# A new prologue for a gated cross-attention and FFN block: weights loaded in place, tested with sums on TensorE, rounded by two engines

## The diff under test

Only blocks 0 and 1 have new step tables (`PROLOGUE` and the new `FIRST`); the other blocks keep `ORDER`. The weights go straight into the place of `W` (`W_loaded` is the same memory), four chunks by ScalarE's queue at the start and seven by SyncE's (steps `c.k`), with no staging buffer. VectorE's test of a chunk is one `tensor_scalar` with one source, which turns each low half into a float16 number; TensorE sums these over all partitions (steps `U.k`, four products of 512 columns for a chunk), and VectorE reads the sum once at the end. After the test, ScalarE rounds the even chunks and GpSimd the odd ones in place (steps `r.k`). The attention weights come in three transfers instead of one, the first queries are placed by ScalarE's queue, TensorE does six products on constants at the start, and the order of the steps of blocks 0 and 1 is another. In the tables `m`, `s`, `e` and `p` are steps of the softmax (VectorE, ScalarE, GpSimd), `S` the scores, `T` the transposes of the probabilities, `PV` the product with the values; a plus marks the next block.

```diff
@@ -32,12 +32,13 @@
 
 
 PROLOGUE = steps("""
-    Q.0 k q.0 q.1 W.0 st i.0 W.1 v K Q.1 e.0 i.1 V W.2 S.0 kw qw e.1 S.1 W.3 kr.0 i.2 S.2 S.3 Q.0+ s.0 m.0 p.0 qr.0
-    lr p.1 s.1 m.1 R.0 T.0 rx s.2 K+ m.2 W.4 s.3 p.2 q.0+ S.4 W.5 i.3 i.4 e.2 W.6 PV.0 R.1 T.1 s.4 m.3 S.5 qr.1 m.4
-    p.3 s.5 lc+ i.5 W.7 kr.1 m.5 s.6 i.6 Q.1+ p.4 PV.1 p.5 S.6 i.7 nm.0 m.6 nh.0 T.2 nm.1 S.7 T.3 lt+ p.6 s.7 PV.2
-    e.3 R.2 lx+ PV.3 T.4 k+ qw+ T.5 PV.4 qr.0+ p.7 PV.5 T.6 e.4 e.5 R.3 m.7 To.0 q.1+ nh.1 O.0 e.6 st+ R.4 W.8 R.5
-    nh.2 V+ W.9 W.10 to.0 PV.6 T.7 F.0 e.7 o.0 S.0+ PV.7 To.1 R.6 F.1 nh.3 kw+ R.7 nm.2 s.0+ kr.0+ n2.0 O.1 nm.3
-    X2.0 X2.1 v+ m.0+ to.1 i.0+ o.1 x2.0 kr.1+ n2.1 rx+ S.1+ lr+ x2.1 s.1+ e.0+ qr.1+ m.1+
+    q.0 q.1 qw k K W.0 W.1 W.2 qr.0 kw Q.0 Q.1 st qr.1 U.0 U.1 v kr.0 s.0 m.0 c.4 kr.1 s.1 r.0 r.1 V m.1 i.0 S.0 s.2
+    i.1 S.1 r.2 S.2 S.3 e.0 lt+ lc+ lx+ s.3 e.1 p.0 e.2 i.2 p.1 m.2 U.2 S.4 T.0 i.3 c.5 p.2 R.0 m.3 Q.0+ T.1 K+ i.4
+    W.3 PV.0 p.3 S.5 s.4 q.0+ lr c.6 r.3 m.4 i.5 c.7 W.4 R.1 p.4 s.5 PV.1 T.2 e.3 Q.1+ k+ T.3 m.5 S.6 c.8 e.4 q.1+
+    S.7 U.3 i.6 rx PV.2 qw+ U.4 R.2 p.5 T.4 PV.3 U.5 nm.0 T.5 To.0 PV.4 e.5 qr.0+ PV.5 R.3 i.7 s.6 R.4 e.6 r.4 s.7
+    p.6 kw+ T.6 nm.1 U.6 O.0 nh.0 m.6 U.7 R.5 c.9 kr.0+ W.5 r.5 c.10 m.7 to.0 qr.1+ PV.6 T.7 p.7 e.7 nh.1 kr.1+ V+
+    W.6 PV.7 R.6 R.7 W.7 r.6 nh.2 st+ o.0 nm.2 W.8 U.8 W.9 nh.3 r.7 To.1 n2.0 S.0+ nm.3 v+ to.1 W.10 r.8 O.1 U.9
+    X2.0 U.10 r.9 S.1+ o.1 s.0+ n2.1 r.10 F rx+ X2.1 x2.0 x2.1 i.0+ m.0+ B
 """)
 ORDER = steps("""
     L1.0 i.1 S.2 L1.1 L1.2 s.2 Q.0+ g.0 p.0 L1.3 l.0 lt+ L1.4 a1.0 a1.1 lc+ S.3 S.4 f.0 e.1 p.1 a1.2 l.1 L1.5 lx+
@@ -51,6 +52,18 @@
     kr.1+ X2.0 to.1 sy o.1 s.0+ n2.1 w3.3 a3.7 m.0+ x2.0 qr.0+ qr.1+ i.0+ X2.1 x2.1 rx+ e.0+ L4.2 y.0 z.0 z.1
     L4.3 s.1+ m.1+ lr+
 """)
+FIRST = steps("""
+    L1.0 i.1 L1.1 S.2 S.3 p.0 l.0 L1.2 Q.0+ s.1 lr L1.3 m.1 g.0 L1.4 s.2 e.0 lt+ a1.0 p.1 a1.1 e.1 a1.2 l.1 lx+ lc+
+    D.0 S.4 L1.5 f.0 h.0 l.2 g.1 L1.6 S.5 l.3 h.1 l.4 D.1 l.5 l.6 l.7 a1.3 f.1 g.2 a1.4 i.2 L1.7 i.3 f.2 h.2 i.4 g.3
+    f.3 g.4 p.2 K+ w2.0 h.3 s.3 PV.0 PV.1 f.4 i.5 g.5 f.5 a1.5 L2.0 kw+ L2.1 g.6 L2.2 f.6 g.7 h.4 L2.3 f.7 L2.4 L2.5
+    a1.6 q.0+ S.6 S.7 m.2 L2.6 L2.7 p.3 Q.1+ m.3 h.5 w2.1 D.2 D.3 a1.7 PV.2 PV.3 s.4 h.6 m.4 L3.0 L3.1 b2.0 k+ h.7
+    e.2 nh.0 s.5 w2.2 e.3 L3.2 e.4 a2.0 To.0 a2.1 a2.2 e.5 b2.1 a2.3 a2.4 p.4 m.5 b2.2 b2.3 L3.3 w2.3 b2.4 s.6 s.7
+    PV.4 b2.5 w2.4 w2.5 b2.6 w2.6 b2.7 w2.7 a2.5 a2.6 PV.5 O.0 m.6 m.7 i.6 L3.4 L3.5 nh.1 p.5 kr.0+ D.4 b3.0 nm.0
+    nm.1 a2.7 q.1+ st+ b3.1 b3.2 e.6 L3.6 nh.2 PV.6 to.0 PV.7 o.0 V+ b3.3 w3.0 i.7 To.1 w3.1 e.7 D.5 mv b3.4 L3.7
+    a3.0 a3.1 b3.5 a3.2 nh.3 qw+ O.1 L4.0 S.0+ D.6 b3.6 L4.1 p.6 a3.3 p.7 S.1+ nm.2 n2.0 nm.3 w3.2 a3.4 a3.5 v+ D.7
+    b3.7 a3.6 kr.1+ X2.0 to.1 sy o.1 s.0+ n2.1 w3.3 a3.7 m.0+ x2.0 qr.0+ qr.1+ i.0+ X2.1 x2.1 rx+ e.0+ y L4.2 z.0
+    z.1 L4.3 s.1+ m.1+ lr+
+""")
...
-    STAGES = 3
+    FIRST_CHUNKS, TEST_SLOTS, STAGES = 4, 2, 3
+    ACT_CHUNKS, POOL_CHUNKS = range(0, CHUNKS, 2), range(1, CHUNKS, 2)
     assert CHUNKS * CHUNK == W_COLS and CHUNKS == sum(step[0] == "W" for step in PROLOGUE)
+    WARM_UPS = 6
+    LOW_ONES = 0x4000
+    ALL_EXACT = 2.0 * P * CHUNKS * CHUNK // BANK
...
 
+        with nc.sbuf_tensor("W_loaded", [P, W_COLS], F32) as W_loaded:
+            pass
...
@@ -253,7 +278,9 @@
 
 
         def table(n):
-            return PROLOGUE if isinstance(n, int) and n == 0 else ORDER
+            if isinstance(n, int) and n < 2:
+                return FIRST if n else PROLOGUE
+            return ORDER
...
-                    if kind in ("qr", "kr") and here:
+                    if kind in ("qr", "kr") and here and not (kind == "qr" and isinstance(blk, int) and blk == 0):
                         place_parts(blk, kind, k)
+                    if kind == "c" and weights:
+                        at = k * CHUNK
+                        sp.dma_start(W_loaded[:, at:at + CHUNK], w_all[:, at:at + CHUNK])\
+                            .then_inc(chunk_in[k], 16)
                     if kind == "D" and here and not (isinstance(blk, int) and blk == 0):
                         transpose_probs(blk, k)
...
 
-            load_xT(0)
-            sp.dma_start(aw[:].rearrange("p w k e -> p (w k e)"), attn_w[:, :]).then_inc(attn_w_in, 16)
+            sp.dma_start(wq.rearrange("p k e -> p (k e)"), attn_w[:, 0:KE * E]).then_inc(wq_in, 16)
             load_c(0)
             load_x(0)
+            sp.dma_start(aw[:, 2:4].rearrange("p w k e -> p (w k e)"), attn_w[:, 2 * KE * E:]).then_inc(wvo_in, 16)
...
 
-            def body(n, ffn_on=True, attn=True, next_head=True):
+            def body(n, ffn_on=True, attn=True, next_head=True, weights=False):
                 j = n - 1
                 for kind, k, ahead in table(n):
                     blk = n + ahead
                     here = next_head if ahead else attn
+                    if kind == "r" and weights and k in POOL_CHUNKS:
+                        pool.wait_ge(chunk_tested, k + 1)
+                        pool.tensor_copy(W[:, k * CHUNK:(k + 1) * CHUNK], W_loaded[:, k * CHUNK:(k + 1) * CHUNK])\
+                            .then_inc(pool_rounded, 1)
                     if kind == "l" and ffn_on:
...
 
-                        dve.wait_ge(chunk_in[k % STAGES], 16 * (k // STAGES + 1))
-                        wait(dve, chunk_tested, k)
-                        w_bits = wnat[:, k % STAGES].bitcast(I32)
-                        if k == 0:
-                            dve.tensor_scalar(wlow[:], w_bits, LOW_BITS, None, ALU.bitwise_and)\
-                                .then_inc(chunk_tested, 1)
-                        else:
-                            dve.scalar_tensor_tensor(wlow[:], w_bits, LOW_BITS, wlow[:], ALU.bitwise_and,
-                                                     ALU.bitwise_or).then_inc(chunk_tested, 1)
-                    if kind == "F" and weights and k == 0:
-                        dve.wait_ge(chunk_tested, CHUNKS)
-                        dve.tensor_reduce(low_all[:], wlow[:], AX_X, ALU.max).then_inc(flag_steps, 1)
+                        dve.wait_ge(chunk_in[k], 16)
+                        wait(dve, chunk_summed, k + 1 - TEST_SLOTS)
+                        dve.tensor_scalar(wlow[:, k % TEST_SLOTS], W_loaded[:, k * CHUNK:(k + 1) * CHUNK].bitcast(I32),
+                                          LOW_BITS, LOW_ONES, ALU.bitwise_and, ALU.bitwise_or)\
+                            .then_inc(chunk_tested, 1)
+                    if kind == "F" and weights:
+                        dve.wait_ge(chunk_summed, CHUNKS)
+                        dve.tensor_reduce(low_max[:], ffn[0][0:1, :], AX_X, ALU.max).then_inc(flag_steps, 1)
                         dve.wait_ge(flag_steps, 1)
-                        dve.tensor_scalar(inexact[:], low_all[:], 1.0, None, ALU.min).then_inc(flag_steps, 1)
-                    if kind == "F" and weights and k == 1:
-                        dve.wait_ge(flag_sum, 1)
-                        dve.tensor_copy(flag[:], ffn[0][0:1, 0:1]).then_inc(flag_ready, 1)
+                        dve.tensor_scalar(low_over[:], low_max[:], ALL_EXACT, 512.0, ALU.subtract, ALU.mult)\
+                            .then_inc(flag_steps, 1)
+                        dve.wait_ge(flag_steps, 2)
+                        dve.tensor_scalar(low_over[:], low_over[:], 1.0, None, ALU.min).then_inc(flag_steps, 1)
+                        dve.wait_ge(flag_steps, 3)
+                        dve.tensor_copy(flag[:], low_over[:]).then_inc(flag_ready, 1)
                     if kind == "st" and here:
                         head_stats(blk)
                     if kind == "st" and isinstance(blk, int) and blk == 0:
...
         def _(act):
-            def load_chunk(i):
-
-                if i >= STAGES:
-                    act.wait_ge(chunk_rounded, i - STAGES + 1)
-                    act.wait_ge(chunk_tested, i - STAGES + 1)
-                at = i * CHUNK
-                act.dma_start(wnat[:, i % STAGES], w_all[:, at:at + CHUNK]).then_inc(chunk_in[i % STAGES], 16)
-
+            act.dma_start(wk.rearrange("p k e -> p (k e)"), attn_w[:, KE * E:2 * KE * E]).then_inc(wk_in, 16)
+            act.dma_start(xT[:], xT_in[0]).then_inc(xT_loaded, 16)
             act.dma_start(gates_in[:], gains.partition_broadcast(P)).then_inc(gates_loaded, 16)
+            for i in range(FIRST_CHUNKS):
+                act.dma_start(W_loaded[:, i * CHUNK:(i + 1) * CHUNK], w_all[:, i * CHUNK:(i + 1) * CHUNK])\
+                    .then_inc(chunk_in[i], 16)
             act.dma_start(cols[:].rearrange("p a m -> p (a m)"), scale_cols[:, :]).then_inc(scales_in, 16)
             act.dma_start(bo_tg[:], bo.rearrange("(a n) -> a n", a=1).partition_broadcast(P)).then_inc(scales_in, 16)
             act.dma_start(s3_tg[:], w3s.rearrange("(a n) -> a n", a=1).partition_broadcast(P)).then_inc(scales_in, 16)
-            for i in range(STAGES):
-                load_chunk(i)
             act.wait_ge(gates_loaded, 16)
```

(111 more changed lines are left out.)

## What the kernel has to compute

```python
x = x + jnp.tanh(g_xattn[0]) * xattn(_layernorm(x), ctx_1024, ctx_1024, Wq, Wk, Wv, Wo, bo)
x = x + jnp.tanh(g_ffn[0]) * ffn(_layernorm(x), ...)
# xattn: scores = qh @ kh.T / sqrt(16), causal mask, softmax, att @ vh, concat @ Wo.T + bo
# ffn, with _tlin(x, w, s) = einsum('bsi,oi->bso', x, w) * s
h = silu(_tlin(x, w1_w, w1_s)) * _tlin(x, w2_w, w2_s)   # 256 -> 1024
h = gelu(_tlin(h, h1_w, h1_s), approximate=False)       # 1024 -> 1024
h = gelu(_tlin(h, h2_w, h2_s), approximate=False)       # 1024 -> 1024
return _tlin(h, w3_w, w3_s)                             # 1024 -> 256
```

## The kernel as it stood

| | us |
|---|---|
| three runs | 1783.09, 1783.31, 1780.82 (median 1783.09) |
| profiled execution, its own time | 1782.42 |
| its span in the profile | 1780.2 |
| first scores of block 0 | start at 32.16 |
| first FFN matrix product in the chain of waits | starts at 85.47 |
| TensorE busy in the stretch 85.5 to 137.5 | 52.00 of 52.00 |
| TensorE busy in the stretch 347 to 400 | 52.80 of 53.00 |
| TensorE busy, whole span | 1717.8 (96%) |
| VectorE, ScalarE, GpSimd busy, whole span | 1316.9, 1313.5, 1093.8 |

### Profiler output for the unedited kernel

How to read it: one execution, slowest core, us unless ns; L and a number is a source line. 1 busy time by engine, 2 the same in 40 slices (tenths; PEclk the granted TensorE clock), 3 DMA queues, 4 the chain that set the end, 5 groups by cost and what they waited for, 6 DMA issues and landing times.

```text
span 1780.2 us, 39563 instructions
## 1 busy us (share of the span) xinstructions
PE 1717.8 (96%) x11078; PEld 1473.0 (83%) x11078; DVE 1316.9 (74%) x2771; ACT 1313.5 (74%) x3022; POOL 1093.8 (61%) x1647
## 2 busy tenths in 40 slices
PE   4599999999999999999999999999999999999998
PEld 3488888888888888888888888888888888888886
DVE  4877777777777777777777777777777777777764
ACT  3677777777777778777778777777777778777774
POOL 3567556567656567656667656656755656765652
PEclk7699999999999999999999999999999999999999
DMA  8544444544444544444544444554444444444420
GB/s 291 198 115 119 124 136 136 141 120 116 124 130 136 141 129 113 118 133 132 147 132 114 114 133 133 143 142 112 120 125 136 136 141 117 118 121 132 118 60 7
DMA packets 362523, 229.29 MB, mean 129 GB/s; under 512 B 274688, under 2 KB 332288, under 8 KB 360960
## 3 DMA queue, kind: packets, MB, share of 16 engines
q1 hardware_dynamic: 360336, 217.14, 43.9%
q10 hardware_dynamic: 2160, 11.81, 1.7%
HBM read 113.53 MB, written 41.94 MB: 87 GB/s over the span
## 4 chain that ended last, share of the span: by engine, by line
PE 87%; issue 3%; DVE 3%; ACT 1%; POOL 1%; DVEq 0%; POOLq 0%; ACTq 0%
PE ffn L983 68%; PE work L923 12%; PE pv L974 3%; PE s_bank L958 2%; PE work L1063 2%; DVE x L737 1%; DVE x2n L751 1%; DVE stats L740 1%; ACT probs L823 0%; DVE moments L743 0%; POOL hb L515 0%; DVEq L252 0%; DVE full L653 0%; POOL ha L510 0%; ACT L840 0%
## 5 line engine op out<-in xcount | busy, mean ns | idle before, releaser
L983 PE MATMUL ffn<-hb,W 128*128 128x512 f32 x2048 | 504.4, 399 | 1.4 <-POOL hb L515 1.3
L660 DVE TENSOR_REDUCE full<-ffn 128x256 f32<-128x512 f32 x512 | 349.4, 687 | 180.9 <-PE ffn L983 176.5
L983 PE MATMUL ffn<-ha,W 128*128 128x512 f32 x2048 | 479.8, 391 | 1.2 <-POOL ha L510 1.2
L983 PEld LDWEIGHTS ffn<-ha,W 128*128 128x128 f32 x2048 | 378.2, 188 | 80.6 <-POOL ha L510 2.4
L983 PEld LDWEIGHTS ffn<-hb,W 128*128 128x128 f32 x2048 | 375.2, 188 | 82.2 <-POOL hb L515 8.6
L823 ACT ACTIVATE probs<-probs,exp_bias 128x128 f32<-128x128 f32 x1024 | 320.9, 390 | 42.9 <-POOL exp_bias L478 41.8
L470 POOL TENSOR_TENSOR p_parts<-probs,p_parts 128x512 f16<-128x512 f32 x256 | 298.5, 1166 | 20.5
L983 PE MATMUL ffn<-x2T_hi,W 128*128 128x256 f32 x1024 | 257.7, 288 | 1.2 <-DVE full L653 0.6
L515 POOL TENSOR_TENSOR hb<-full,hb 128x256 fp32r<-128x256 f32 x256 | 187.4, 737 | 113.1 <-ACT full L841 105.3
L983 PE MATMUL ffn<-x2T_lo,W 128*128 128x256 f32 x1024 | 254.2, 284 | 0.0
L841 ACT ACTIVATE full<-full,cols 128x256 f32<-128x256 f32 x512 | 253.0, 494 | 0.0
(11 more groups left out here) (86 smaller groups left out, 2438.9 us busy)
## 6 DMA issues: line engine op xcount, KB each, us to landing
k<-k_saved SPq DMA_DIRECT2D x256, 128.0 KB, 2.7
q<-q_saved SPq DMA_DIRECT2D x256, 128.0 KB, 2.7
k_saved<-k_parts SPq DMA_DIRECT2D x32, 512.0 KB, 2.9
q_saved<-q_parts SPq DMA_DIRECT2D x32, 512.0 KB, 2.9
wnat<-in_ffn_w ACTq DMA_DIRECT2D x11, 1024.0 KB, 6.4
xT<-in_x_T SPq DMA_DIRECT2D x32, 256.0 KB, 3.2
cT<-in_ctx_T SPq DMA_DIRECT2D x32, 256.0 KB, 3.3
x_in<-in_x SPq DMA_DIRECT2D x32, 256.0 KB, 3.6
```

The lines of the kernel that those rows point to most:

```text
L660: dve.tensor_reduce(full[:, m % 4], src[:].rearrange("p (a t) -> p t a", a=2), AX_X, ALU.add).then_inc(done, 1)
L983: return pe.matmul(dst, w, h, **flags)
```

## Timing with the edit

New time over old: 0.9985, so close to no change.

| us | before | after |
|---|---|---|
| median of all runs (16 each, side by side) | 1780.58 (1777.26 to 1783.31) | 1777.98 (1775.37 to 1779.75) |
| profiled execution, its own time | 1782.42 | 1777.76 |
| its span | 1780.2 | 1775.9 |
| first scores of block 0 start | 32.16 | 30.78 |
| first FFN product starts | 85.47 | 78.78 |

The ratio is 0.9985, with a 95% interval of 0.9978 to 0.9992: faster, but by 2.6 us in the medians (0.15%) and not by 17. The profiled execution of before lies 1.8 us above the median of its runs, so the two profiles differ by more (4.3 us of span) than the medians.

What follows compares the result with a forecast made beforehand. A chain, with no engine full, bounds the prologue, DMA its floor; TensorE bounds the rest. 11 + 7 is 18 us, about 17 after GpSimd and the DMA floor: first FFN product 85.5 to 68, time 1766 us, range 1755 to 1776.

Steps and rivals of the forecast that it cites:

- The start of the scores: Block 0's prologue: early Wq and first queries placed from ScalarE's queue start the scores at 21 us instead of 32, 11 earlier.
- early Wq: Prologue start: Wq loaded by itself, since the first product waited until 8.0 us for all attention weights; part of the 11 us.
- second queue: Queries' return, holding TensorE 11.1 us: first queries placed from ScalarE's queue; part of the 11 us.
- GpSimd's roundings: Five chunks, some 3.4 us each, together 17 us, added to the engine that also splits the probabilities.
- VectorE's tests: Between softmax steps: eleven one-source tests take 13.4 us; about 13.5 of 26.9 us go, about half, 7 us, on the chain.
- The floor of transfers: Prologue DMA: both queues busy 73% of 86 us, some 63 us of transfers that stay; it can hardly end before 66 us.
- What the prologue loses comes off the end nearly one for one: From the first FFN product on: TensorE is full, about 52 us a block, so prologue savings shorten the time, if block 1 keeps pace.

## Afterwards

### Why the prediction was wrong

The main cause of the small gain: the first scores of block 0 start 1.4 us earlier (30.8 us instead of 32.2), not 11. They wait for queries and keys to be written to DRAM and read back, and this way got longer instead of shorter: 15.4 us from the issue of the second write to the first scores, where the kernel before took 11.9. So of the 4.9 us by which the second write is issued earlier (15.4 instead of 20.3 us) 3.5 are lost on the way. The writes now run beside the weight chunks that the change issues at the start. Cutting those four transfers to an eighth brought the writes down from 7.7 and 8.2 us to 3.0 and 3.8, the first scores from 30.8 to 26.6 us and the first FFN product from 78.8 to 74.8.

- **The start of the scores is the step that failed.** The prediction had the first scores at 21 us instead of 32, from an early Wq and from a second queue for reading the queries back, without a sum for the way between. The early Wq works: the first product on it starts at 5.51 instead of 8.00 us, and the keys are ready for writing 2.5 us earlier than before. What the second queue is worth by itself was not tested. Two things were missing.
  - The write beside other transfers was put at no cost. The chunks are issued by ScalarE and the write by SyncE, and that did not keep them apart: with two 1 MB chunks still under way at its issue, the keys' write took 8.2 us where it had taken 2.8. This is in line with the Trainium skill ("DMA: Bandwidth & Descriptors", Rules for kernel authors), by which transfers issued from different engines run on the same 16 DMA engines and interleave, and spreading them saves issue time only; the trace agrees, by 8.2 us against 2.8. In two other runs (GpSimd's roundings doubled, and all roundings on ScalarE) the writes went out some 1.75 us earlier, and still landed within 0.5 us of the same time. With the chunks cut the scores start at 26.6 us, so 4.2 of the missing 9.8 us are this contention.
  - The rest of the way was put too short. With the keys' write issued at 15.4 us, scores at 21 leave 5.6 us for write and read back. The kernel before took 11.9 us from its second write (20.26) to the first scores (32.16), and with the chunks cut it was still 11.6 us: the write lands at 18.8 us, four reads are issued one behind the other by 20.9, and the last lands at 26.5.

- **VectorE's tests: of about the right size, but not shown to be the whole cause.** The prediction let 13.5 us of VectorE's work go and counted half of it, 7 us, on the chain. Eleven tests took 14.1 us. The stretch from the first scores to the first FFN product fell from 53.3 to 48.0 us, and with every test done twice it was 53.7 again. But the doubled tests put 13 us of busy time into the stretch, while the change had taken 7.5 us out of it (18.8 to 11.3); at that price the tests explain some 3 of the 5.3 us. What the new order of steps, ScalarE's fewer roundings (17.1 to 9.5 us in the stretch) and TensorE's higher granted clock (0.60 before, 0.78 after, each a mean over time at 1.2 and at 2.4 GHz) bring was not taken apart.

- **GpSimd's roundings: on the chain, as said, but neither size was right.** The prediction counted 17 us on GpSimd, and the five took 10.4. Of that it took only about 1 us off the sum, for them and the transfers together. Five more of them, 9.5 us, lengthened the stretch by 6.7 us; by that slope the first five would cost about 7 us, an estimate that no run shows, for with them on ScalarE the stretch was 1.2 us longer, not shorter. The stretch as a whole came out near: the prediction's 21 and 68 us put 47 us between scores and FFN, and it was 48.0. That is luck in part, as its own two terms, at the prices measured, would have made the stretch longer, and what made up for it was not counted.

- **The floor of transfers did not bind.** The prediction held that the prologue could hardly end before 66 us, since the 63 us in which the queues were busy would stay. They did stay (64 us), but they did not set the end. With 10.1 MB of 21 taken out, the stretch after the first scores stayed at 48.5 us, and the end came at 74.1 us, as with the four first chunks cut alone (74.8). Transfers set the start of the scores; after it the steps of the engines set the pace, GpSimd's and VectorE's among them.

- **"What the prologue loses comes off the end nearly one for one", if block 1 keeps its pace: it did not.** Of 6.7 us at the first FFN product 2.1 were gone two blocks later. The new tables put the load of block 1's residual rows (the x to which the attention is added) behind SyncE's branch on the flag; it is issued at 79.2 us though its buffer was free at 74.5, GpSimd waits 5.7 us for it with the bias of the exponentials behind, and TensorE stops for 2.1 us. With the load put back ahead of the branch, the lead was 7.2 us at the first FFN product, 8.4 us one block later and 7.1 us at block 2, and the time was 1774.79 us (ratio 0.9967 to the kernel before, against 0.9985). From block 1's first FFN product to block 2's 1.4 us are still lost (1.0 in the changed kernel); TensorE waits 0.9 us there for transposed probabilities, which it did not before, and no run took that away. After block 2 the lead of the changed kernel stays as it is to the last block.

The sum, by terms: instead of 11 + 7 - 1 = 17 us the traces have 1.4 at the start, 5.3 in the stretch behind it and 2.1 given back, 4.6 us. In the medians it is 2.6, since the profiled execution of the kernel before was 1.8 us above its median. The forecast also counted from a median of three runs, 1783.09 us, where sixteen gave 1780.58.

### What to carry to other kernels

Early bulk loads are not free because another queue issues them: ask which small transfer of the first chain will run beside them, and price that transfer as it lands under load. Before forecasting a new start, read off how long the same way takes in the trace at hand; here it was 11.9 us from write to scores. A busy share of the transfer engines is no floor until a run with fewer bytes says so. Where an in-order queue gets a branch or a wait on a late flag, look for what was issued ahead of it before and now stands behind it.

### What the runs showed of the hardware

A write of 0.5 MB that landed 2.8 us after its issue took 8.2 us while 1 MB loads from another queue were unfinished, and 3.8 us when those loads carried an eighth of their bytes. Issued 1.75 us earlier beside the same loads, it landed at the same time (23.50 against 23.53 us). The first four reads back of the keys, 128 KB each, landed in 3.4 to 5.6 us even with the early loads cut, beside other reads.

Two engines that were busy 68% (DVE, 32.57 of 48.00) and 78% (POOL, 37.38 of 48.00) of a stretch had less slack than these shares suggest: 13 us more on DVE lengthened the stretch by 5.7 us, 0.4 us for each us added, and 9.5 us more on POOL by 6.7 us, 0.7 for each. With more work on DVE, POOL was also busy 4.7 us longer with the same work (42.08 against 37.38).
